# Routing by groups of tiles inside the combining stage, and experts that finish their rows and scatter them to the output

### What is the reference?

```python
xn = _layernorm(x)
x = x + gnn(xn, ...) + mix(xn, ...)      # the combining stage
h = _layernorm(x)
# the mixture: T = 3125 nodes, E = 8 experts, C = ceil(1.25*T/E) = 489 slots each
probs = softmax(h @ gate_w + gate_b);  idx = argmax(probs);  prb = probs[idx]
one_hot = jax.nn.one_hot(idx, E)
pos = (cumsum(one_hot, axis=0) * one_hot).sum(-1) - 1   # place in the expert's queue
kept = pos < C
buf = zeros((E, C, D)).at[idx, where(kept, pos, C)].set(h, mode='drop')
hmid = relu(einsum('ecd,edf->ecf', buf, w1) + b1)       # F = 1024
ybuf = einsum('ecf,efd->ecd', hmid, w2) + b2
y = ybuf[idx, minimum(pos, C - 1)] * (prb * kept)
x = x + nan_to_num(y, nan=0, posinf=1e4, neginf=-1e4)
```

### What was edited?

Three things are done differently. The loops of the combining stage and of the experts are unrolled. Routing is done by groups of five tiles: `choose` picks each node's expert, `places` and `place` work out its slot from a running count (`carry`), and GpSimd scatters the group's tiles while later groups are still being combined. A row in the sorted buffer is 272 floats wide: 256 channels, the node's number, and eight logits less their maximum; nodes without a slot get an index beyond the buffer, which the DMA skips. The groups' residuals are stored to the output first. Each expert then makes the node numbers and gate factors from its rows (`slot_exp`, `tokens`), fetches the residual rows of its nodes from the output in slot order (`fetch_x2`), and in `results` scales its rows, replaces non-finite values, adds the residual, and scatters the rows to the output (`send_rows`). The second buffer, the gather back and the last pass over all tiles are gone.

```diff
-        xl = region[:, 0:NT * 256].rearrange("p (t c) -> p t c", t=NT)
+        xl = region[:, 0:NT * ROW].rearrange("p (t c) -> p t c", t=NT)      # ROW = 272
...
 # SyncE
+            for g in range(NODE_TURNS):
+                sp.wait_ge(S["x2_var"], g + 1)
+                sp.dma_start(out_v[:, g * TB:(g + 1) * TB, :], resid[:, g * TB:(g + 1) * TB, :]).then_inc(S["x2_stored"], 16)
...
-            for g in range(NODE_TURNS):
-                sp.wait_ge(S["out_ready"], g + 1)
-                sp.dma_start(out_v[:, g * TB:(g + 1) * TB, :], resid[:, g * TB:(g + 1) * TB, :]).then_inc(S["out_stored"], 16)
...
 # GpSimd
-            for t in range(NT):
-                pool.indirect_dma_start(buf_dram[:], bass.IndirectOffsetOnAxis(ap=scat_i[:, t:t + 1], axis=0),
-                                        xl[:, t, :], None).then_inc(S["scattered"], 16)
...
-            for t in range(NT):
-                pool.indirect_dma_start(xl[:, t, :], None, ybuf_dram[:], bass.IndirectOffsetOnAxis(
-                    ap=gath_i[:, t:t + 1], axis=0)).then_inc(back_in[t // TB], 16)
+            def scatter(i):
+                pool.wait_ge(S["slots_ready"], i + 1)
+                pool.wait_ge(S["xl_stored"], TB + (i + 1) * TB)
+                for t in range(i * TB, (i + 1) * TB):
+                    pool.indirect_dma_start(buf_dram[:], bass.IndirectOffsetOnAxis(ap=scat_i[:, t:t + 1], axis=0), xl[:, t, :], None,
+                                            bounds_check=TRASH - 1, oob_is_err=False).then_inc(S["scattered"], 16)
...
+            for i in range(3):
+                add_gnn(i)
+            scatter(0)
+            add_gnn(3)
+            scatter(1)
+            add_gnn(4)
+            for i in range(2, NODE_TURNS):
+                scatter(i)
...
+            def fetch_x2(e):
+                s = e % 2
+                pool.wait_ge(S["tok_ready"], e + 1)
...
+                if e > 1:
+                    pool.wait_ge(S["rows_final"], 4 * (e - 1))
...
+                for c in range(4):
+                    r = slot_rows(c)
+                    pool.indirect_dma_start(x2s[r, s, c, :], None, out, bass.IndirectOffsetOnAxis(ap=tok_i[r, s, c:c + 1], axis=0),
+                                            bounds_check=NPAD - 1, oob_is_err=False).then_inc(x2s_in[s], 16)
+
+            def send_rows(e):
+                s = e % 2
+                for c in range(4):
+                    r = slot_rows(c)
+                    pool.wait_ge(S["rows_final"], 4 * e + c + 1)
+                    pool.indirect_dma_start(out, bass.IndirectOffsetOnAxis(ap=tok_i[r, s, c:c + 1], axis=0), yst[r, s, c, :], None,
+                                            bounds_check=NPAD - 1, oob_is_err=False).then_inc(y_out[s], 16)
+
+            fetch_x2(0)
+            fetch_x2(1)
+            for e in range(E):
+                send_rows(e)
+                if e + 2 < E:
+                    fetch_x2(e + 2)
...
 # ScalarE: behind the eight Relus of expert e, for expert e + 1
+            def slot_exp(e):
+                act.wait_ge(xb_in[e % 2], 32 * (e // 2 + 1))
+                A.activation(chosen[:, e % 2], xb[:, e % 2, :, D + 1:D + 1 + E], ACT.Exp).then_inc(S["slot_exp"], 1)
...
 # VectorE
+            def choose(g):
...
+                link(V.tensor_reduce(rcol[:, 0, :], l3, AX.X, ALU.max))
+                link(V.tensor_tensor(below, l3, bc(rcol[:, 0, :], 2, E), ALU.subtract))
+                link(V.tensor_scalar(per_tile(0), below, 0.0, None, ALU.is_ge))
+                link(V.scalar_tensor_tensor(per_tile(1), per_tile(0), -float(E), bc(iota8, 1, TB), ALU.mult, ALU.add))
+                link(V.tensor_reduce(rcol[:, 1, :], per_tile(1), AX.X, ALU.min))
+                last = V.tensor_tensor(per_tile(2), per_tile(1), bc(rcol[:, 1, :], 2, E), ALU.is_equal)
...
+            def place(g):
+
+                dve.wait_ge(S["pre_ps"], g + 1)
+                link(V.tensor_tensor(per_tile(3), ps[:, 7, 64:64 + TB * E].rearrange("p (t e) -> p t e", e=E), per_tile(2), ALU.mult))
...
+                V.tensor_tensor(scat_i[:, g * TB:(g + 1) * TB], rcol[:, 4, :], rcol[:, 3, :], ALU.add).then_inc(S["slots_ready"], 1)
+                link(V.tensor_reduce(rt[:, 4, 0:E], rt[:, 2, :].rearrange("p (t e) -> p e t", e=E), AX.X, ALU.add))
+                link(V.tensor_tensor(carry[:, (g + 1) % 2], carry[:, g % 2], rt[:, 4, 0:E], ALU.add))
...
 # in the loop over groups i, behind om_var:
+                if i > 1:
+                    place(i - 2)
...
 # at the end of the group:
+                if i > 0:
+                    choose(i - 1)
+            place(NODE_TURNS - 2)
             take_logits(NODE_TURNS)
...
+            choose(NODE_TURNS - 1)
+            place(NODE_TURNS - 1)
...
+            def tokens(e):
+                s = e % 2
+                dve.wait_ge(S["slot_exp"], e + 1)
+                if e > 1:
+                    dve.wait_ge(y_out[s], 64 * (e // 2))
+                link(V.tensor_reduce(prb[:, s, 0, :], chosen[:, s], AX.X, ALU.add))
+                link(V.reciprocal(prb[:, s, 1, :], prb[:, s, 0, :]))
+                V.tensor_scalar(tok_i[:, s, :], xb[:, s, :, D], float(NPAD), None, ALU.add).then_inc(S["tok_ready"], 1)
...
+            def results(e):
...
+                for c in range(4):
...
+                    V.tensor_tensor(y, ps[r, 5 + c % 2, 0:D], b2_sb[r, s, :], ALU.add).then_inc(S["yst_ready"], 1)
+                    dve.wait_ge(S["yst_ready"], 4 * e + c + 3)
+                    link(V.tensor_scalar(y, y, prb[r, s, 1, c:c + 1], None, ALU.mult))
+                    V.tensor_scalar(fin.bitcast(I32), y, 0.0, 0.0, ALU.mult, ALU.is_equal)
+                    link(V.tensor_scalar(big, y, -FLT_MAX, -1.0, ALU.is_lt, ALU.mult))
+                    link(V.scalar_tensor_tensor(big, y, FLT_MAX, big, ALU.is_gt, ALU.add))
+                    link(V.tensor_scalar(big, big, 1e4, None, ALU.mult))
+                    link(V.copy_predicated(big, fin.bitcast(I32), y))
+                    if c == 0:
+                        dve.wait_ge(x2s_in[s], 64 * (e // 2 + 1))
+                    V.tensor_tensor(y, x2s[r, s, c, :], big, ALU.add).then_inc(S["rows_final"], 1)
+
+            rows_copied(0)
+            tokens(0)
+            for e in range(E):
+                if e + 1 < E:
+                    rows_copied(e + 1)
+                    tokens(e + 1)
+                results(e)
...
 # TensorE
+            def places(g):
+
+                pe.wait_ge(S["hot_ready"], g + 1)
+                pos = ps[:, 7, 64:64 + TB * E]
+                T.matmul(pos, tri, rt[:, 2, :], start=True, stop=False, skip_group_check=True)
+                for j in range(TB - 1):
+                    T.matmul(pos[:, (j + 1) * E:], ones, bc(rt[:, 2, j * E:(j + 1) * E], 1, TB - 1 - j),
+                             start=False, stop=False, skip_group_check=True)
+                T.matmul(pos, ones, bc(carry[:, g % 2], 1, TB), start=False, stop=True, skip_group_check=True).then_inc(S["pre_ps"], 1)
...
             for i in range(NODE_TURNS + 1):
+                if i > 1:
+                    places(i - 2)
                 for j in range(TB):
```

### What did one profiled run look like?

The page is one execution under the profiler, slowest core; times in us unless marked ns, Lnnn a source line. Parts: engine busy times, 40 slices in busy tenths (PEclk is TensorE's granted clock), DMA queues, the critical chain, the costliest instruction groups (busy, mean ns, idle before and its releaser), DMA issues. The chain is left out here.

```text
span 1100.7 us, 22719 instructions
## 1 busy us (share of the span) xinstructions
PE 927.0 (84%) x5975; PEld 791.0 (72%) x5975; DVE 674.2 (61%) x1582; ACT 388.9 (35%) x981; POOL 492.1 (45%) x481
## 2 busy tenths in 40 slices
PE   1588689999999999999999998996029999999900
PEld 0366579999999999999999997994016666666600
DVE  5865579888888888888888884885201111110046
ACT  0366334444434444444444343455001111111123
POOL 2500247777777777777777771121440000000073
PEclk9799689999999999999999999996559999999955
DMA  8341224444444444444444443001131333331034
GB/s 287 163 169 40 63 66 116 116 118 116 118 116 120 117 119 114 118 118 118 118 116 117 116 122 110 1 2 75 57 117 57 115 117 118 118 118 62 18 104 138
DMA packets 85669, 116.33 MB, mean 106 GB/s; under 512 B 44633, under 2 KB 64402, under 8 KB 83090
## 3 DMA queue, kind: packets, MB, share of 16 engines
q0 software_dynamic: 22800, 68.59, 20.8%
q1 hardware_dynamic: 56242, 40.41, 12.9%
q10 hardware_dynamic: 6608, 7.09, 1.9%
HBM read 94.71 MB, written 21.32 MB: 105 GB/s over the span
## 5 line engine op out<-in xcount | busy, mean ns | idle before, releaser
L383 POOL DMA_INDIRECT w_sb<-y_dram,idx_sb x416 | 399.6, 961 | 212.0 <-issue 93.1
L1141 PE MATMUL ps<-region 128*128 128x96 f32 x2496 | 348.2, 276 | 0.0
L1141 PEld LDWEIGHTS ps<-region 128*128 128x128 f32 x2496 | 313.7, 193 | 0.0
L786 DVE TENSOR_TENSOR region<-ps,w_sb 128x384 f32<-128x384 f32 x416 | 210.6, 548 | 0.0
L1139 PE MATMUL ps<-region 128*128 128x96 f32 x832 | 168.9, 285 | 3.3 <-DVE region L786 2.4
L515 ACT COPY region<-ps 64x96 f32<-64x96 f32 x208 | 48.5, 233 | 288.5 <-PE ps L1141 282.9
L1113 PE MATMUL ps<-fc_r,h_r 128*128 128x256 f32 x836 | 146.9, 298 | 3.2 <-DVE h_r L773 3.2
L1139 PEld LDWEIGHTS ps<-region 128*128 128x128 f32 x832 | 127.5, 191 | 23.7 <-issue 9.0
L428 POOL DMA_INDIRECT region<-ybuf_dram,gath_i x25 | 30.2, 1210 | 242.2 <-DMA ybuf_dram<-zT 234.9
L782 DVE TENSOR_TENSOR region<-ps,w_sb 128x256 f32<-128x256 f32 x208 | 88.4, 425 | 59.6 <-DMA w_sb<-y_dram,idx_sb 54.9
L1113 PEld LDWEIGHTS ps<-fc_r,h_r 128*128 128x128 f32 x836 | 118.1, 192 | 5.9 <-issue 3.6
(11 more groups left out here) (188 smaller groups left out, 950.6 us busy)
## 6 DMA issues: line engine op xcount, KB each, us to landing
w_sb<-in_w SPq DMA_DIRECT2D x8, 1024.0 KB, 4.6
zT<-in_w SPq DMA_DIRECT2D x8, 1024.0 KB, 5.2
es_r<-es_hl SPq DMA_DIRECT2D x212, 32.0 KB
w_sb<-y_dram,idx_sb POOLq DMA_INDIRECT x416
buf_dram<-zT POOLq DMA_DIRECT2D x1, 3912.0 KB, 11.2
es_hl<-zT POOLq DMA_DIRECT2D x2, 1696.0 KB, 7.8
idx_sb<-in_src SPq DMA_DIRECT2D x208, 1.0 KB
resid<-in_x SPq DMA_DIRECT2D x5, 640.0 KB, 10.2
```

The costliest lines, as they stand in the source:

```text
L383: pool.indirect_dma_start(xg[:, k, j, :], None, y_dram[:], bass.IndirectOffsetOnAxis(ap=idx_sb[:, k, j:j + 1], axis=0)).then_inc(rows_in[k ...
L786: last = V.tensor_tensor(prod[:, b, j, 128:512].rearrange("p (c a u) -> p c a u", c=3, a=2), bc(w[:, j, 128:256].rearrange("p (a u) -> p a ...
L1141: last = T.matmul(bank[:, :, c - 1:8:8 - c], prod[:, b, j, c * P:(c + 1) * P], bc(m[:, 0:c + 1:c], 1, 2), start=False, stop=(j == GT - 1 a ...
```

### How fast was the old version?

| what | value |
|---|---|
| device time, three runs | 1103.9, 1103.76, 1101.47 us |
| span of the profiled execution | 1100.7 us |
| PE (matmul) busy | 927.0 us, 84% |
| PEld (weight load) busy | 791.0 us, 72% |
| DVE (VectorE) busy | 674.2 us, 61% |
| POOL (GpSimd) busy | 492.1 us, 45% |
| ACT (ScalarE) busy | 388.9 us, 35% |
| HBM traffic | 94.71 MB read, 21.32 MB written |

### What was predicted before the run?

The prediction saw a serial stretch (routing, 50.9 us), then TensorE, then a serial tail (55.8 us) as the bounds. It took 1103.8 - 48 (tail) - 14 (routing, net), about 1042 us, range 1025 to 1060.

### Did it help?

Faster: a run takes 4.8% less time than it did.

The changed kernel takes 1049.86 us, the median of four runs (1048.92 to 1052.64), beside 1103.83 us for the kernel before on the same chip. The ratio is 0.9519 with a 95% interval of 0.9503 to 0.9535, so 53 us are gone. The span of the profiled execution is 1046.8 us, against 1100.7 us.

The account below looks back on a forecast made before the run.

Parts of the forecast that it names:

- the experts keep their pace: Eight experts: finishing costs no time, as a chunk's products take 3.46 us, about the bound of VectorE's chain.
- twenty scatters leave the path for 25 us: Routing: twenty of twenty-five scatters move under the combining, a gain of 25 us; net of added combining work, 14 us.
- about 8 us remain behind the last matmul: Tail: one chunk's VectorE chain (3.4 us), one scatter issue (about 1 us) and its landing remain, a gain of 48 us.
- the combining grows by 11 us: Combining stage: `choose` and `place` add 2.5 us in four groups, 10 us, plus 1 us for the wait for `places`.
- The feared side: Experts: finishing does not overlap, seven experts wait 13.6 + 10 us each, 165 us return, about 1207 us; slower given 0.03.

### Why was the prediction right, and where its terms were off?

The main cause of the measured gain, 54.0 us, is that most of the work behind the last matmul is gone. Before, a gather back of 25 tiles, passes over five groups and the stores stood there for 55.8 us with no expert running; after, 13.2 us are left. With that part of the change alone, the routing put back as it was, the kernel took 1058.0 us against 1104.5 us. The rest is the routing, which nets 11 us in the spans: 25.9 us off the stretch ahead of the experts and 14.9 us on to the combining stage.

**That the experts keep their pace** was right. They take 223.4 us before and 223.5 us after, while VectorE's busy time in that stretch goes from 21.9 to 103.2 us and GpSimd's from 0 to 63.9 us. The reason given, a finishing chain no longer than a chunk's products, holds: the chain of the last chunk (the last quarter of an expert's rows) took 3.3 us, and a chunk's products take 3.46 us.

**That twenty scatters leave the path for 25 us** was right. With the routing still by groups but all scatters issued at its end, the kernel took 1075.8 us, 26 us more. The stretch from the end of the combining to the first expert matmul fell by 25.9 us, which is a sum: 24.1 us less of scatters and 3.9 us less of slots, as only the last group's are worked out there, against 2.5 us more for which the last tiles' gate matmuls wait, now for the fourth group's slots, and 0.3 us elsewhere. The prediction had counted the scatters alone.

**That about 8 us remain behind the last matmul** is a term that was mis-sized; it measured 13.2 us. Chain, issue and landing took 6.4 us, from 1033.6 to 1040.0 us, less than the 8 us allowed. What the sum lacked is the drain, an instruction with which GpSimd closes the program: it begins at the last indirect DMA, lasts 9.1 us and ends 6.6 us behind the landing. With the last expert's scatters left out, the drain fell under the matmuls and the kernel took 1040.4 us, 9.5 us less, where the landing alone would have given 3 us. Before the change the drain ended at 1090.5 us, 10 us ahead of the end of the program, so it cost nothing there.

**That the combining grows by 11 us** is the other mis-sized term; it measured 14.9 us, in three parts. The new work itself came out about as charged, 10 us for operations and 1 us for a wait: beside the kernel with the routing put back, whose combining is unrolled too but has none of this work, the five groups are longer by 0.0, 1.3, 3.1, 2.9 and 2.5 us, 9.8 us in all, counting the third as long as the fourth. Against that, the combining with the routing put back is 2.0 us shorter than before, which the sum did not count; unrolling its loop is the likely reason, but no run changed that alone.

The third part was not foreseen: a wait that took TensorE's clock down. TensorE's gate matmuls for the next tiles wait for the slots of an earlier group, the slots come late, and TensorE idles for 1.58 us in the third group. Its granted clock then went from 1.00 to 0.50, and the group took 24.9 us where the next took 17.8 us, 7.1 us more. With 1.9 us of filler matmuls (their results are not used) ahead of that wait in the third and fourth groups, the clock stayed at 1.00, the groups took 17.8 and 17.9 us, and the kernel took 1042.2 us, 7.6 us less. Filler in the third group alone, 3.6 us of it, had only moved the fall to the fourth, behind a wait of 1.31 us, and the kernel took 1051.4 us.

In sum, the forecast of 1042 us was 7.9 us low. The clock, 7.1 us, and the tail, 5.2 us, were missing from it; 2.0 us for the shorter groups, 1.2 us for the new work, 0.9 us for the stretch ahead of the experts and 0.3 us elsewhere went the other way. So the forecast came this near in part by luck: nothing in it allowed for the clock or the drain, and gains that it had not counted, or had put too low, made up for a part of them.

**The feared side**, that each expert would wait for its chains and indirect DMAs and the kernel take 1207 us, did not come about: TensorE was busy for 223.5 us of the 223.6 us that the eight experts take.

### What carries over to other kernels?

Finish each block's rows while the next block's matmuls run, and scatter them from there: 81 us of vector work and 64 us of indirect DMA issue cost nothing under 223 us of matmuls, and 42.6 us of tail went. When new waits are put on TensorE, read the granted clock group by group; a wait of 1.6 us cost 7 us here, and filler in the wait gave it back. When a change puts an indirect DMA of GpSimd last, add the rest of its drain to the tail, here 6.6 us behind the landing, or end with a DMA of another engine where the rows allow it (which was not tried here).

### What did the hardware show that was not expected?

The drain of GpSimd took 9.1 us where its last indirect DMA was one of the program's last instructions, and it ends the program. With the last four scatters left out it took 8.8 us, and in the kernel before 24.1 us, where it began ahead of the last gathers. Counted from the end of the last indirect DMA's own record on GpSimd, it ended 7.8, 7.5 and 4.7 us later. The Trainium skill (VectorE: DVE Perf Modes, The DRAIN you can't avoid) says that the drains of a program's preamble and postamble are constant at about 12 ns on all five engines. The closing drains here, one to an engine on a line of the program itself, are not of one size: 7 ns on SyncE, 0.5 us on VectorE, 0.7 us on ScalarE, 4.1 us on TensorE's weight queue and 9.1 us on GpSimd. Whether they are the drains that the page means, no run shows; for the end of this program the measurement decides.

TensorE's clock fell from its full level to half, 2.4 to 1.2 GHz, behind an idle wait of 1.58 us in a stretch that was otherwise nearly full of matmuls, and again behind one of 1.31 us when the filler moved it. A wait of 0.15 us at the same place of the next group was not followed by a fall. Once down, the clock read 0.50 from 725 to 735 us, though TensorE had no pause from the end of the wait on, 0.65 from 735 to 740 us and 1.00 from there. So the price was not the wait but the half-speed group behind it.

A five-element operation of VectorE with two inputs stood for 2.06 us, from 717.37 to 719.43 us, beside GpSimd's addition of 128x1280, which ended at 719.41 us; others like it take 0.17 us. Before, the operation held was a later one with a single input, for 2.6 us; now `place` stands behind the one that is held, so the slots come that much later. The Trainium skill (SBUF — State Buffer, Who interferes with whom) says that a VectorE instruction with two SBUF inputs contends with a GpSimd instruction that reads SBUF and waits until that is through. The trace agrees: the operation ends 0.02 us behind the addition.
